# Two statistics steps of the attention stage at another place in the tile

## The edit

`a_ln1_stats(t + 1)` is emitted behind the maxima and exponentials of the first head group instead of at the head of the tile. `a_ln2_acc(t)` is emitted at the end of its own tile for every tile, instead of in the next tile between the exponentials of the first and second group; `a_ln2_fin(t - 1)` stays there.

```diff
--- before.py
+++ after.py
@@ -845,15 +845,14 @@
                     if ptasks:
                         prep_emit(ptasks.pop(0))
 
-            if t + 1 < nt:
-                a_ln1_stats(t + 1)
             if t == 0:
                 a_qkT(0)
             a_scores(t, 0)
             a_sm_max(t, 0)
             a_sm_exp(t, 0)
+            if t + 1 < nt:
+                a_ln1_stats(t + 1)
             if t > 0:
-                a_ln2_acc(t - 1)
                 a_ln2_fin(t - 1)
             a_scores(t, 1)
             a_sm_max(t, 1)
@@ -896,8 +895,7 @@
             a_res(t)
             if t + 1 < nt:
                 a_qkv(t + 1, 2)
-            if t + 1 >= nt:
-                a_ln2_acc(t)
+            a_ln2_acc(t)
             if t + 2 < nt:
                 xin_ld[t + 2] = dma(
                     "syncq", xin[t % 2], xc[(t + 2) * T:(t + 3) * T, :],
```

## What the kernel has to compute

```python
def _layernorm(x, axis=-1, eps=1e-5):
    m = jnp.mean(x, axis=axis, keepdims=True)
    v = jnp.var(x, axis=axis, keepdims=True)
    return (x - m) / jnp.sqrt(v + eps)
...
        qkv = (x @ w_qkv).reshape(b, s, 3, H, DH)
...
        scores = jnp.einsum('bihd,bjhd->bhij', q, k) * scale
...
        allowed = (j <= i) & (j > i - WINDOW)
        scores = jnp.where(allowed, scores, -jnp.inf)
        attn = jax.nn.softmax(scores, axis=-1)
        out = jnp.einsum('bhij,bjhd->bihd', attn, v).reshape(b, s, d)
        return out @ w_out
...
    x = x + _L0_attn_ref(_layernorm(x, axis=-1), L0_attn_w_qkv, L0_attn_w_out)
    x = x + _L0_ffn_ref(_layernorm(x, axis=-1), L0_ffn_W1, L0_ffn_b1, L0_ffn_W2, L0_ffn_b2)
```

## Where the time went without the edit

| | before |
|---|---|
| time, median of 2 | 3440.96 us (3440.79 to 3441.14) |
| profiled execution, its time / its span | 3442.4 us / 3440.8 us |
| spans of the 8 cores | 3423.9 to 3440.8 us |
| busy share PE, DVE, ACT | 66%, 61%, 33% |
| between 1300 and 1600 us (attention), busy of 300 us: PE, DVE, ACT | 172.94, 166.71, 117.75 us |
| granted clock in that stretch | 0.72 |
| between 2100 and 3400 us (feed-forward), granted clock | 0.98 |

### Profiler output for the unedited kernel

How to read it: one execution, slowest core, us unless ns; L and a number is a source line. 1 busy time by engine, 2 the same in 40 slices (tenths; PEclk the granted TensorE clock), 3 DMA queues, 4 the chain that set the end, 5 groups by cost and what they waited for, 6 DMA issues and landing times.

```text
span 3440.8 us, 42832 instructions; the slowest of 8 cores (3423.9 to 3440.8 us)
## 1 busy us (share of the span) xinstructions
PE 2266.9 (66%) x13019; PEld 1073.8 (31%) x13196; DVE 2086.4 (61%) x3711; ACT 1137.8 (33%) x2064; POOL 17.8 (1%) x36
## 2 busy tenths in 40 slices
PE   0456565665655655556556548888888888888886
PEld 0233232332323323323233213333333333333333
DVE  1344445354446555565565557777777877777775
ACT  1344434444443343443343412222222222222221
POOL 0000000000000000000000000000000000000000
PEclk9877676767766767767767669999999999999999
DMA  4211111121211111112222240000000000000000
GB/s 162 86 53 62 59 65 56 56 62 50 65 47 59 50 44 56 49 56 65 65 74 65 61 139 18 21 25 25 25 25 25 25 25 25 25 25 25 25 25 19
DMA packets 94360, 170.83 MB, mean 50 GB/s; under 512 B 41138, under 2 KB 41394, under 8 KB 93619
## 3 DMA queue, kind: packets, MB, share of 16 engines
q1 hardware_dynamic: 84480, 125.86, 12.0%
q10 hardware_dynamic: 5044, 25.44, 2.1%
q0 software_dynamic: 4608, 16.78, 1.2%
HBM read 126.09 MB, written 41.95 MB: 49 GB/s over the span
## 4 chain that ended last, share of the span: by engine, by line
PE 51%; DVE 21%; ACT 14%; issue 8%; DMA 4%; DVEq 1%; ACTq 1%; SPq 0%; POOLq 0%
PE psC L1181 14%; PE psA L976 7%; PE psB L976 7%; PE psA L550 5%; ACT hqT L1165 4%; PE psB L550 4%; DVE probs L706 3%; PE psC L778 3%; PE psC L550 3%; DVE cells L650 3%; DVE wqch L426 2%; ACT probs L677 2%; DVE cells L655 2%; ACT qT L603 2%; ACT probsT L738 1%
## 5 line engine op out<-in xcount | busy, mean ns | idle before, releaser
L1181 PE MATMUL psC<-W2qT,hqT 128*128 128x512 bf16 x1984 | 478.8, 389 | 133.5 <-ACT hqT L1165 131.0
L1181 PEld LDWEIGHTS psC<-W2qT,hqT 128*128 128x128 bf16 x2048 | 191.5, 99 | 371.1 <-issue 174.0
L976 PE MATMUL psA<-W1qT,xqT 128*128 128x512 bf16 x992 | 256.0, 401 | 3.7 <-issue 2.9
L1000 DVE TENSOR_REDUCE cells<-h_sb 128x1 f32<-128x1024 f32 x128 | 156.2, 1220 | 151.7 <-ACT h_sb L993 141.7
L976 PE MATMUL psB<-W1qT,xqT 128*128 128x512 bf16 x1008 | 242.3, 380 | 0.8
L755 PE MATMUL psC<-probsT,v_hist 128*64 128x128 bf16 x1024 | 76.6, 293 | 222.8 <-ACT probsT L738 222.8
L948 DVE TENSOR_TENSOR tib<-t1a,tfb 128x1024 f32<-128x1024 f32 x160 | 196.1, 1225 | 16.6
L568 DVE CAST k_sb<-psB 128x1024 bf16<-128x1024 f32 x32 | 39.2, 1225 | 239.0 <-PE psB L550 239.0
L706 DVE TENSOR_SCALAR probs<-probs,cells 128x256 bf16<-128x256 bf16 x512 | 146.6, 286 | 55.7 <-DVE probs L706 0.7
L550 PE MATMUL psA<-wqkv_sb,xlnT 128*128 128x512 bf16 x481 | 169.1, 528 | 10.0 <-issue 8.6
L1165 ACT ACTIVATE hqT<-psF 128x1024 bf16<-128x1024 bf16 x64 | 65.5, 1023 | 319.3 <-PE psF L1155 319.3
(11 more groups left out here) (159 smaller groups left out, 3735.3 us busy)
## 6 DMA issues: line engine op xcount, KB each, us to landing
wstage<-w SPq DMA_DIRECT2D x256, 256.0 KB, 2.8
xin<-xc SPq DMA_DIRECT2D x32, 512.0 KB, 4.1
x1sp<-x1b SPq DMA_DIRECT2D x32, 512.0 KB, 2.9
y<-outbuf POOLq DMA_DIRECT2D x32, 512.0 KB, 5.0
x1b<-x1sp SPq DMA_DIRECT2D x22, 512.0 KB, 4.2
w2td<-w2st SPq DMA_DIRECT2D x64, 128.0 KB, 2.1
W2qT<-w2td ACTq DMA_DIRECT2D x4, 2048.0 KB, 13.9
wstgA<-wqkv ACTq DMA_DIRECT2D x8, 768.0 KB, 4.4
```

Of the source, the lines that this page charges most:

```text
L976: e.matmul(out=p[:, nn * 512:(nn + 1) * 512], lhsT=xqT[:, cc * 128:(cc + 1) * 128], rhs=W1qT[:, cc * HF + jj * 1024 + nn * 512: cc * HF + ...
L1000: op("dve", lambda e, jj=j, c=cl: e.tensor_reduce(out=c[:, FH + jj:FH + jj + 1], in_=h_sb[:, jj * 1024:(jj + 1) * 1024], axis=AX.X, op=ALU ...
L1181: pv = op("pe", lambda e, nn=n, kk=k: e.matmul(out=psC[:, nn * 512:(nn + 1) * 512], lhsT=hqT[:, kk * 128:(kk + 1) * 128], rhs=W2qT[:, kk * ...
```

## Expected

The prediction took a VectorE-ScalarE chain at each attention tile's start as the bound, no engine being full. Tile gains of 97 us plus 3 us for the clock took 3441 to 3341 us, range 3315 to 3364.

## Timing with the edit

Faster: a run takes 3.1% less time than it did.

| | before | after |
|---|---|---|
| time, median | 3444.99 us (10 runs) | 3334.41 us (11 runs) |
| ratio to before | 1 | 0.9689, 95% interval 0.9667 to 0.9712 |
| profiled execution, its time / its span | 3442.4 / 3440.8 us | 3332.16 / 3330.5 us |
| mean granted clock, slowest core | 0.825 | 0.836 |
| busy PE, DVE, ACT (whole span) | 2266.9, 2086.4, 1137.8 us | 2275.6, 2085.8, 1137.8 us |

The change is faster by 3.1%. VectorE (DVE) and ScalarE (ACT) do the same work, to 0.6 us; only waiting went away.

The account below looks back on a forecast made before the run.

Parts of the forecast that it names:

- That head moves behind the exponentials: 2.1 us earlier.: Tile start: VectorE's input read (1.22 us) and three small operations move back, so the first maximum and exponential come 2.1 us earlier.
- The gap shrinks by about 1.05 us.: Between first and second groups' exponentials, 6.8 us: residual passes (2.5 us) leave; squaring pass (1.25) and variance operation (0.2) enter.
- The passes at the end of the tile are free.: Tile's end: the two residual passes cost nothing, since ScalarE idles 8.17 us there until the next input lands.
- The gain reaches the end of the tile.: Attention stage: everything later, up to the next tile's scores, hangs on these exponentials, so 3.15 us per tile should arrive.
- The clock.: Before the third group's scores: TensorE's idle stretch falls from 5.15 to about 3 us; 3 us in all counted.
- The rival by which the clock turns the gain into a loss: Attention tiles: 16 more wide matmuls at lower clock, about 3.6 us each tile, 112 us in all; no separate chance given.
- 2.5 us for the last tile: Last attention tile: a gain of 2.5 us, against 3.15 us for each of 30 tiles and about 0.5 in the first.

## Looking back

### Why the prediction was right, and what its sum hid

**The main cause.** Before, VectorE stood 4.54 us in the tile looked at, and 142.9 us over the 32 tiles, waiting on two ScalarE passes over the residual tile that were queued behind the first group's exponentials. Their result was not needed for the attention, but the small VectorE operations that read it stood ahead of the second group's maxima in VectorE's order. The change moved the passes to the end of their tile. With that move alone the kernel took 3291.55 us, 0.9554 of before (0.9539 to 0.9569), a larger gain than that of the whole change (0.9689). With the input statistics moved alone it took 3440.78 us in one execution, next to before's 3442.93 to 3450.9, and the first normalisation came no earlier.

**The time.** Forecast were 3341 us, 100 us less; measured were 3334.41 us, and by the ratio 107 us less. Per tile 3.15 us were forecast and 3.37 measured. In the tile looked at the first normalisation moved up by 3.09 us (13.17 to 10.08 behind the v copy).

**"That head moves behind the exponentials: 2.1 us earlier."** The head is VectorE's work on the next tile's input statistics. As a shift this was right: the first maximum came 2.12 us earlier against the v copy. As a gain of its own it was wrong. With the statistics moved alone the first exponential also came 2.1 us earlier, and the first normalisation 0.2 us later. The squaring pass that moved along stood in front of the residual passes in ScalarE's queue and gave the time back.

**"The gap shrinks by about 1.05 us."** The gap is the stretch from the first to the second group's exponentials; the forecast took the two residual passes (2.5 us) out of it and put the squaring pass and a small VectorE operation (1.45) in. It went from 6.81 to 6.02 us, 0.79 less. Most of the missing 0.26 stands in ScalarE's order: after the change the last step of the residual statistics, an operation of 0.20 us started at 1501.94, stands ahead of the second group's exponential, whose maximum is done at 1501.90, so that it starts 0.33 us behind that maximum instead of 0.15.

The greater error is that the gap was taken as the path. VectorE's order is the path: there the residual passes cost not 2.5 but 4.5 us. They held back the statistics' last operations, the second maxima and then the first group's normalisation, all of which could have run beneath the first group's exponentials. Put in its place, the squaring pass costs VectorE a wait of 1.45 us in the tile shown, 44.4 us in all. The forecast had this price in its sum, and it is real: with the squaring pass back at the head, and everything else as changed, the kernel took 3295.26 and 3297.87 us in its two quickest executions.

**The sum was partly luck.** The forecast gave 2.1 us to the head and 2.5 to the passes, less 1.45: 3.15. The runs give nothing to the head and 4.54 to the passes, less 1.45: 3.09. The two agree because two stretches that have nothing to do with each other are of nearly one length: VectorE's input statistics take 2.11 us, and the first residual pass stood behind the remaining exponentials for 1.99 us after VectorE had finished the first maxima (1519.80 to 1521.79). For the parts alone terms of this kind fail: 78 us for the passes against 154 us measured (3445 us times 0.0446, by the ratio), and 65 us for the head against none.

**The passes at the end of the tile are free.** Right. With the passes done twice there, the ratio to before was 0.9692, against 0.9689.

**The gain reaches the end of the tile.** Right. In tiles 16 to 29 the first normalisation came 3.10 us earlier and the next v copy 3.31 us earlier. Nothing on the way absorbed it.

**The clock.** Forecast were 3 us from a shorter idle stretch ahead of the third group's scores. That stretch fell from 5.15 to 3.03 us in the tile looked at. There those scores still ran at 0.58 us for four, as at the lower level (1.2 GHz), against 0.39 us just before the idle stretch; but in 14 of the first 31 tiles they ran at 0.38 to 0.47 us, which no tile did before. So the clock did hold more often, as forecast. It was worth nothing there: the maxima of these scores came 3.09 us earlier (tiles 16 to 29), no more than the first normalisation. With the input statistics moved alone the score matmuls of the first and third groups (L625 into psA) gained as much, 59.7 us in all, where it was 64.0 before and is 59.8 with the whole change, and the kernel was no faster. What the clock gave in time stands at another place, the second projection: in tiles 16 to 29 the last ScalarE step ahead of its result (L738) came 2.91 us earlier, the copy of its result (L568) 3.26. Its row among the costliest groups of the page, of before, then of after:

```profile
L550 PE MATMUL psB<-wqkv_sb,xlnT 128*128 128x512 bf16 x511 | 128.9, 410 | 0.2 <-issue 0.2
```

```profile
L550 PE MATMUL psB<-wqkv_sb,xlnT 128*128 128x512 bf16 x512 | 123.6, 397 | 0.0
```

One such matmul lasts 379 ns at the higher level and about 631 at the lower, so the mean of 397 instead of 410 says that fewer ran at the lower one, 5.3 us in all (estimated from the two sums, one matmul of before not being recorded). The rival by which the clock turns the gain into a loss (3456 us) did not come about: from the first to the last v copy the granted clock rose from 0.71 to 0.73. Its price, 3.6 us for 16 such matmuls at the lower level, was of the right size: 16 times the 252 ns between the two durations are 4.0 us.

**Where the rest stands.** The two profiled executions differ by 110.3 us: 104.6 in 31 tile periods and 5.4 behind the last v copy. A shift of 3.09 us in 31 tiles would be 96 us. In tiles 1 to 15 it was larger, 3.40 us at the first normalisation (12.53 to 9.13 us behind the v copy) and 3.44 at the next v copy. Of this, 0.3 us per tile is VectorE's wait for the input tile's DMA, 4.3 us in five of these tiles before and none after. Behind the last v copy the forecast had 2.5 us for the last tile; its first normalisation came 4.45 us earlier (11.06 to 6.61) and its residual sum 4.43. There is no next tile whose squaring pass could take the passes' place, so the last tile shows their whole cost of 4.5 us.

The Trainium skill, Perfetto Trace Analysis, section Optimization Strategy, says to find the gaps of the engine in question within the stretch in question, to see which semaphore it waits on, and to make that dependency start sooner. The trace agrees, with one addition: VectorE was busy only about 56% of the stretch from 1300 to 1600 us (166.71 of 300 us), and its gap of 142.9 us was worth 145 us, or 4%, all the same (31 periods of 1823.5 us before, 1678.5 with the passes moved alone). The Trainium skill, ScalarE: Activation LUTs, section What ACT_TABLE_LOAD costs, gives 186 ns and 0.833 ns per element for an activation with immediate scale and bias, 1039 ns by estimate for the 1024 elements of a pass; the trace has 1057.

### What to carry to other kernels

- Work whose result nobody needs soon is not free because its engine has room on average. Ask what is queued behind it, and behind the instruction that reads it, on every engine that takes its instructions in order: here 2.5 us of ScalarE work cost 4.5 us of VectorE time in each tile. The view that finds it is who waited for the tile, in us and times.
- When a change moves a bundle, look at each instruction's place by itself. One ScalarE pass, moved along with operations that it feeds, took back 1.4 us in each tile of a gain that was over 4.

### What was not expected of the hardware and the schedule

- With the input statistics moved alone, a first exponential that starts 2.1 us earlier was worth nothing. The run with the earliest first normalisation (9.01 us behind the v copy) had one of the latest first exponentials (5.60).
- Over 4 us less waiting at the start of each tile passed on whole, and a little more: with the residual passes moved alone the first normalisation came 4.40 us earlier and the next v copy 5.22 us (tiles 16 to 29). The whole change has 3.10 and 3.31. The additional 0.8 us stands in the next tile's projections: the last step of weight preparation ahead of them (L426) came 4.29 us earlier, the copy of the first projection's result (L560) 4.72, that of the second's (L568) 5.15. The second projection's 16 matmuls took 4.03 us in before, 3.73 with the whole change and 3.63 with the residual passes moved alone, which is all of them at the higher level; the first's took 5.20 us for 16 where before has 5.16 for the 15 that were recorded. The granted clock from the first to the last v copy was 0.71, 0.73 and 0.74 in this order. Why the clock is higher when the projections start earlier was not tried.
